# Joint 64x64 blocks in attention, and a ring of three PSUM banks in the forward transforms

### Which function is being tuned?

```python
def fourier_layer(v, W1, W2):                       # 4 layers, v: 16 images x 32 channels x 64 x 64
    x_ft = rfft2(v)
    out_ft[:, :, :12, :12]  = einsum('bixy,ioxy->boxy', x_ft[:, :, :12, :12], W1)
    out_ft[:, :, -12:, :12] = einsum('bixy,ioxy->boxy', x_ft[:, :, -12:, :12], W2)
    return irfft2(out_ft)
v = relu(batchnorm(fourier_layer(v) + conv1x1(v)))  # no relu after the last layer

def attention(src):                                 # 32 sequences x 192 tokens x 64
    q, k, v = src @ Wq.T + bq, src @ Wk.T + bk, src @ Wv.T + bv
    mask = (q[:, :, 0] != 0) & (k[:, :, 0] != 0)    # by row
    prob = softmax(where(mask, q @ k^T / 8, -1e9)); prob = where(mask, prob, 0)
    return (prob @ v) @ Wo.T + bo

h = concat([fourier_operator(x), txt], axis=1)
h = h + attention(layernorm(h))
h = h + slice_attention(layernorm(h))
h = h + recurrence(layernorm(h))
h = h + experts(layernorm(h))
```

### What was edited?

Forward transforms: the turns of V and of Y1 share three banks (0, 1, 4) in one order, and the two banks along y become 2 and 3, so that banks 5 to 7 hold only the transform along x. The wait for the XS copies of the group before moves from the turn of Y1 to the transform along x. Of the four Y1 copies of a group two go to VectorE. The XS copies are spread over the steps of the next group instead of its first three. The matmuls that only kept the clock, one a step at the end and six behind it, are gone. Attention: the two pairs of a turn share tiles, one pair on each half of the contraction rows; projections, scores, the turns of the probabilities, heads and the output projection are 64x64 blocks in four quadrants, and the probabilities are kept without zeros. Biases are added in copies, the output bias by GpSimd on H. The largest score enters the exponential as its bias, so that no centred copy is written. ScalarE takes one of the two copies of the turned probabilities. The mask is applied to the projected output. The steps of eight turns are put in order by given phases, no two pairs in lockstep. The recurrence is untouched.

The diff of the forward transforms, and behind it the new steps of attention (the lines that they replace are in the kernel above):

```diff
+    def ring(nq):
+        order = []
+        for t in range(NSUB * (nq + 1)):
+            q, s = divmod(t - NSUB, NSUB)
+            if t < NSUB * nq:
+                order.append((t, -1))
+            if q >= 0 and 3 <= s <= 5:
+                order.append((q, s - 3))
+        return order
+    def ring_bank(nq, entry):
+        return (0, 1, 4)[ring(nq).index(entry) % 3]
     def pe_forward(pe, n0, nq, source, first):
+        order = ring(nq)
+        def bank_free(entry):
+            e = order.index(entry)
+            if e >= 3:
+                t, g = order[e - 3]
+                if g < 0:
+                    pe.wait_ge(s_vb, NSUB * n0 + t + 1)
+                else:
+                    pe.wait_ge(s_t1, 3 * (n0 + t) + g + 1)
+            return (0, 1, 4)[e % 3]
         def turn(t):
             q, s = divmod(t, NSUB)
             if not first:
                 pe.wait_ge(s_v, NSUB * (n0 - 1) + t + 1)
-            if not first or t >= 3:
-                pe.wait_ge(s_vb, NSUB * n0 + t - 2)
+            bank = bank_free((t, -1))
             for j in range(4):
                 piece = slice(512 * s + P * j, 512 * s + P * (j + 1))
-                mm = pe.transpose(ps[:, t % 3, P * j:P * (j + 1)], source[:, q, piece], ident[:])
+                mm = pe.transpose(ps[:, bank, P * j:P * (j + 1)], source[:, q, piece], ident[:])
             mm.then_inc(s_tr, 1)
         def along_y(t):
             k = t % 2
             pe.wait_ge(s_vb, NSUB * n0 + t + 1)
-            if k == 0 and (not first or t >= 4):
-                pe.wait_ge(s_y1, NSUB // 2 * n0 + t // 2 - 1)
+            if k == 0 and t >= 4:
+                u = t // 2 - 2
+                pe.wait_ge(s_y1d if u % 4 >= 2 else s_y1, 2 * (n0 + u // 4) + u % 2 + 1)
             for j in range(4):
                 c = 48 * (4 * k + j)
                 for h in QUARTERS:
-                    mm = pe.matmul(ps[h, 3 + t // 2 % 2, c:c + 48], VB[t % 3][:, j, h], fy[:], start=True, stop=True)
+                    mm = pe.matmul(ps[h, 2 + t // 2 % 2, c:c + 48], VB[t % 3][:, j, h], fy[:], start=True, stop=True)
             mm.then_inc(s_f1, 1)
         def turn_y1(q, g):
             if g == 0:
-                pe.wait_ge(s_y1, NSUB // 2 * (n0 + q + 1))
-                if not first:
-                    pe.wait_ge(s_xa, (n0 + q + NQ - 1) * 8)
-                    pe.wait_ge(s_xd, (n0 + q + NQ - 1) * 8)
+                pe.wait_ge(s_y1, 2 * (n0 + q + 1))
+                pe.wait_ge(s_y1d, 2 * (n0 + q + 1))
+            bank = bank_free((q, g))
             for j in range(4):
-                mm = pe.transpose(ps[:, 5 + g, P * j:P * (j + 1)], Y1[:, 4 * g + j, :], ident[:])
+                mm = pe.transpose(ps[:, bank, P * j:P * (j + 1)], Y1[:, 4 * g + j, :], ident[:])
             mm.then_inc(s_t1p, 1)
         def along_x(q):
             pe.wait_ge(s_t1, (n0 + q + 1) * 3)
+            if not first:
+                pe.wait_ge(s_xa, (n0 + q + NQ - 1) * 8)
+                pe.wait_ge(s_xd, (n0 + q + NQ - 1) * 8)
             for j in range(KY):
                 for h in HALVES:
                     mm = pe.matmul(ps[h, 5 + j // 4, 96 * (j % 4):96 * (j % 4) + 96], T1[:, j, h], fx[:], start=True, stop=True)
@@ -265,12 +293,8 @@
                 along_y(t - 2)
             if q >= 0 and 3 <= s <= 5:
                 turn_y1(q, s - 3)
-            if t >= NSUB * nq + 2 and not first:
-                keep_clock(pe, 0, 1)
             if q >= 0 and s == 7:
                 along_x(q)
-        if not first:
-            keep_clock(pe, 0, 6)
...
+    XA, XD = (0, 2, 4, 5, 6, 7, 8, 8, 8), (0, 1, 3, 4, 5, 5, 6, 8, 8)
+    def xs_share(q, s, nq, done):
+        return slice(3 * s, 3 * s + 3) if q == nq - 1 else slice(done[s], done[s + 1])
...
@@ -298,20 +328,21 @@
             act.wait_ge(s_f1, NSUB * n0 + 2 * u + 2)
             if u % 4 == 0 and not first:
                 act.wait_ge(s_t1p, (n0 + u // 4) * 3)
-            src = ps[:, 3 + u % 2, 0:384].rearrange("p (t k m) -> p t k m", t=8, k=KY)
+            src = ps[:, 2 + u % 2, 0:384].rearrange("p (t k m) -> p t k m", t=8, k=KY)
             nc.scalar.activation(y1_view(u % 4), src, ACT.Copy).then_inc(s_y1, 1)
         def xs(q, part):
-            act.wait_ge(s_f2, n0 + q + 1)
+            if part.start == 0:
+                act.wait_ge(s_f2, n0 + q + 1)
             for b, h, c in xs_parts()[:8][part]:
                 xs_copy(act_copy, q, b, h, c).then_inc(s_xa, 1)
         for t in range(-4, NSUB * (nq + 1) + 3):
             if not first and t + 4 < NSUB * nq:
                 ready(t + 4)
-            if t >= 3 and t % 2 == 1 and (t - 3) // 2 < nq * NSUB // 2:
+            if t >= 3 and t % 2 == 1 and (t - 3) // 2 < nq * NSUB // 2 and (t - 3) // 2 % 4 < 2:
                 y1((t - 3) // 2)
             q, s = divmod(t - 2 * NSUB, NSUB)
-            if not first and q >= 0 and s < 3:
-                xs(q, slice(3 * s, 3 * s + 3))
+            if not first and q >= 0:
+                xs(q, xs_share(q, s, nq, XA))
     def dve_forward(dve, n0, nq, first):
         def vb(t):
@@ -319,25 +350,32 @@
             if t >= 3:
                 dve.wait_ge(s_f1, NSUB * n0 + t - 2)
-            nc.vector.tensor_copy(VB[t % 3].rearrange("p t n -> p (t n)"), ps[:, t % 3, :]).then_inc(s_vb, 1)
+            nc.vector.tensor_copy(VB[t % 3].rearrange("p t n -> p (t n)"), ps[:, ring_bank(nq, (t, -1)), :]).then_inc(s_vb, 1)
         def t1(q, g):
             dve.wait_ge(s_t1p, (n0 + q) * 3 + g + 1)
             if g == 0 and q:
                 dve.wait_ge(s_f2, n0 + q)
-            nc.vector.tensor_copy(T1[:, 4 * g:4 * g + 4, :].rearrange("p k n -> p (k n)"), ps[:, 5 + g, :]).then_inc(s_t1, 1)
+            nc.vector.tensor_copy(T1[:, 4 * g:4 * g + 4, :].rearrange("p k n -> p (k n)"), ps[:, ring_bank(nq, (q, g)), :]).then_inc(s_t1, 1)
+        def y1(u):
+            dve.wait_ge(s_f1, NSUB * n0 + 2 * u + 2)
+            src = ps[:, 2 + u % 2, 0:384].rearrange("p (t k m) -> p t k m", t=8, k=KY)
+            nc.vector.tensor_copy(y1_view(u % 4), src).then_inc(s_y1d, 1)
         def xs(q, part):
-            dve.wait_ge(s_f2, n0 + q + 1)
+            if part.start == 0:
+                dve.wait_ge(s_f2, n0 + q + 1)
             for b, h, c in xs_parts()[8:][part]:
                 xs_copy(nc.vector.tensor_copy, q, b, h, c).then_inc(s_xd, 1)
         for t in range(NSUB * (nq + 1) + 3):
             if t < NSUB * nq:
                 vb(t)
+            if t >= 3 and t % 2 == 1 and (t - 3) // 2 < nq * NSUB // 2 and (t - 3) // 2 % 4 >= 2:
+                y1((t - 3) // 2)
+            q, s = divmod(t - 2 * NSUB, NSUB)
+            if not first and q >= 0:
+                xs(q, xs_share(q, s, nq, XD))
             q, s = divmod(t - NSUB, NSUB)
-            if 0 <= q < nq and 4 <= s <= 6:
-                t1(q, s - 4)
-            q, s = divmod(t - 2 * NSUB, NSUB)
-            if not first and q >= 0 and s < 3:
-                xs(q, slice(3 * s, 3 * s + 3))
+            if 0 <= q < nq and 3 <= s <= 5:
+                t1(q, s - 3)
@@ -756,6 +794,23 @@
     return dict(vector=vector, scalar=scalar, gpsimd=gpsimd)
+def turns(s, nprep, period, steps, before=lambda eng: None):
+    def program(eng):
+        before(eng)
+        eng.wait_ge(s.loaded, 16 * s.n_loaded)
+        eng.wait_ge(s.prep, nprep)
+        for time, t, step in sorted(((period * t + phase, t, step) for t in range(TURNS) for phase, step in steps),
+                                    key=lambda entry: entry[0:2]):
+            step(eng, t)
+    return program
+def two(t, n, w=ROW):
+    return t[:, 2 * n * w:2 * (n + 1) * w]
 def attention(nc, ctx, work, m, d, nth):
...
+    def project_qk(pe, t):
+        pe.wait_ge(s.xt, t + 1)
+        if t:
+            pe.wait_ge(s.pt0, t)
         for j in range(2):
+            for r in HALVES:
+                mm = pe.matmul(ps[r, QB + j, 0:NC * P], wqk[r, D * j:D * (j + 1)], xt[r].rearrange("p c n -> p (c n)"), start=True, stop=True)
+        mm.then_inc(s.proj, 1)
+    def copy_q(act, t):
+        act.wait_ge(s.proj, t + 1)
+        nc.scalar.activation(qT[:].rearrange("p c n -> p (c n)"), ps[:, QB, 0:NC * P], ACT.Identity, bias=bqk[:, 0:1]).then_inc(s.q, 1)
+    def copy_k(dve, t):
+        dve.wait_ge(s.proj, t + 1)
+        nc.vector.tensor_scalar(kT[:].rearrange("p c n -> p (c n)"), ps[:, KB, 0:NC * P], bqk[:, 1:2], None, ALU.add).then_inc(s.k, 1)
+    def project_v(pe, t):
+        pe.wait_ge(s.xt, t + 1)
+        if t:
+            pe.wait_ge(s.free, t)
+        w = D + 3
         for c in range(NC):
+            for b, h in enumerate(HALVES):
+                for k, r in enumerate(HALVES):
+                    mm = pe.matmul(ps[h, VB + k, w * c:w * (c + 1)], xt[r, c, D * b:D * (b + 1)], wv[r], start=True, stop=True)
+        mm.then_inc(s.projv, 1)
+    def add_v(dve, t):
+        w = D + 3
+        dve.wait_ge(s.projv, t + 1)
```

(169 more changed lines are left out.)

74 lines of the change are left out of this document (17 added, 57 removed).

### What did one profiled run look like?

How to read it: one execution, slowest core, us unless ns; L and a number is a source line. 1 busy time by engine, 2 the same in 40 slices (tenths; PEclk the granted TensorE clock), 3 DMA queues, 4 the chain that set the end, 5 groups by cost and what they waited for, 6 DMA issues and landing times. The chain is left out here.

```text
span 2310.7 us, 67561 instructions
## 1 busy us (share of the span) xinstructions
PE 1883.0 (81%) x30239; PEld 1437.9 (62%) x30239; DVE 1491.8 (65%) x3290; ACT 1058.7 (46%) x1833; POOL 162.4 (7%) x106
## 2 busy tenths in 40 slices
PE   5699877898778987779938867886888888858996
PEld 3465665666656666666426656665776777746775
DVE  7656666566656666666544556775778888854543
ACT  5745766456655566555413324443334333312332
POOL 4000000000000000000010022221000000020000
PEclk8889989899888998889968979998989899957998
DMA  2100000100001000000030000000000000000001
GB/s 84 48 2 3 3 2 2 43 1 4 3 2 43 2 4 2 2 2 1 8 82 1 1 1 3 4 3 3 2 2 2 2 3 3 3 1 1 1 1 28
DMA packets 20632, 23.43 MB, mean 10 GB/s; under 512 B 16774, under 2 KB 18823, under 8 KB 19654
## 3 DMA queue, kind: packets, MB, share of 16 engines
q1 hardware_dynamic: 20344, 19.12, 3.0%
HBM read 17.01 MB, written 2.10 MB: 8 GB/s over the span
## 5 line engine op out<-in xcount | busy, mean ns | idle before, releaser
L573 ACT ACTIVATE fno_V<-ps,fno_wb_col 128x512 f32<-128x512 f32 x256 | 164.2, 687 | 211.8 <-DVE fno_XS L521 211.8
L521 DVE BATCH_NORM_STATS2 fno_XS<-ps 128x6 f32<-128x512 f32 x256 | 165.8, 689 | 132.9 <-PE ps L474 132.9
L322 DVE COPY fno_stage<-ps 128x512 f32<-128x512 f32 x200 | 137.7, 691 | 132.8 <-PE ps L229 128.1
L290 ACT ACTIVATE fno_XS<-ps 32x288 f32<-32x288 f32 x256 | 171.5, 670 | 44.5 <-PE ps L257 36.0
L287 DVE COPY fno_XS<-ps 32x288 f32<-32x288 f32 x256 | 171.7, 671 | 27.9 <-PE ps L257 17.9
L474 PEld LDWEIGHTS ps<-fno_iy,fno_XS 48*128 48x128 f32 x2048 | 124.5, 187 | 104.7 <-issue 104.7
L296 ACT ACTIVATE fno_V<-fno_V,fno_agg 128x512 f32<-128x512 f32 x192 | 148.3, 808 | 4.0 <-DVE fno_agg L557 2.6
L474 PE MATMUL ps<-fno_iy,fno_XS 48*128 48x128 f32 x2048 | 149.0, 285 | 0.0
L471 PE MATMUL ps<-fno_V,fno_conv 64*64 64x512 f32 x1024 | 140.4, 619 | 0.6
L229 PE MATMUL ps<-fno_ident,fno_V 128*128 128x128 f32 x768 | 135.4, 305 | 0.0
L250 PE MATMUL ps<-fno_ident,fno_stage 128*128 128x128 f32 x300 | 66.3, 362 | 79.7 <-DVE fno_XS L287 66.2
(11 more groups left out here) (377 smaller groups left out, 4004.5 us busy)
## 6 DMA issues: line engine op xcount, KB each, us to landing
fno_W<-in_modes SPq DMA_DIRECT2D x4, 2304.0 KB, 8.9
out<-H SPq DMA_DIRECT2D x6, 256.0 KB, 4.7
H<-in_txt SPq DMA_DIRECT2D x4, 256.0 KB, 5.2
fno_V<-in_grid SPq DMA_DIRECT2D x2, 336.0 KB
fno_XS<-in_x SPq DMA_DIRECT2D x1, 512.0 KB
fno_V<-in_lifts SPq DMA_DIRECT2D x1, 512.0 KB
image_tokens<-fno_XS SPq DMA_DIRECT2D x16, 32.0 KB
H<-image_tokens SPq DMA_DIRECT2D x2, 256.0 KB, 3.8
```

The costliest lines, as they stand in the source:

```text
L290: return nc.scalar.activation(dst, src, ACT.Copy)
L322: nc.vector.tensor_copy(VB[t % 3].rearrange("p t n -> p (t n)"), ps[:, t % 3, :]).then_inc(s_vb, 1)
L521: nc.vector.bn_stats(stats[:, unit(p, s, e), :], ps[:, 4 + 2 * (s % 2) + e, :]).then_inc(s_st, 1)
L573: act.activation(V[:, 2 * p + e, 512 * s:512 * (s + 1)], ps[:, 4 + 2 * (s % 2) + e, :], ACT.Identity, bias=wb_col[:]).then_inc(s_vw, 1)
```

### What were the times without the change?

| What | Value |
|---|---|
| Median of 3 runs | 2323.57 us |
| The profiled execution | 2312.45 us, span 2310.7 us |
| Busy over the span | TensorE 81%, VectorE 65%, ScalarE 46%, GpSimd 7% |
| Granted TensorE clock, mean of the span | 0.894 |
| A forward Y1 copy on ScalarE (L302, 128x384), mean | 479 ns |
| A forward T1 copy on VectorE (L327, 128x512), mean in 570 to 670 us | 680 ns |

### Did it help?

The kernel now needs 4.4% less time.

The kernel takes 2219.99 us in the median (2216.74 to 2226.96 in four runs) against 2323.25 us before, also the median of four: a ratio of 0.9564, 95% interval 0.9541 to 0.9587. It is faster by 103 us. The forecast was 2210 us. The profiled execution took 2216.74 us, against 2312.45 us before.

A forecast was written before the change was run, and what follows sets the result against it. Attention was taken as bound by TensorE, the forward transforms by waiting for XS copies. From 2323.6 us, 72 us for attention and 42 us for the transforms were subtracted: 2210 us, range 2165 to 2255.

The forecast's parts named there:

- 72 us for attention: Attention: eight turns of two pairs, going from about 20.6 to 10.5 us each, give back about 72 us.
- 42 for the Fourier operator: Forward transforms: about 1.75 us less in each of 24 groups of images, 42 us.
- Attention was held by TensorE: Attention: TensorE work of 13.5 us a turn, partly on half-zero tiles, falls to 5 to 6 us as 64x64 blocks.
- The chain that was left: Attention: output add, next v projection, probabilities, heads, division and output projection in a row, 10.5 us a turn with hand-overs.
- VectorE at 8.5 us behind: Attention: VectorE loses the copy of the zero halves and becomes the next limit at about 8.5 us.
- Its own 20.6 and 10.5 us: Attention: about 20.6 us a turn read from the earlier profile, and 10.5 us expected for the remaining ring.
- The forward transforms were held by a wait: Forward transforms: TensorE idle 18.4 us for XS copies before turning Y1, about 3.3 us a group; wait moves to x transform.
- 16 were forecast: Forward transforms: a group falls from about 17.8 to 16 us, with VectorE at 13.8 us and a 2 us bubble.
- VectorE's added Y1 copies: Forward transforms: half the Y1 copies go to VectorE, 2 x 0.48 us within its 13.8 us a group.
- The dropped clock-keeping matmuls should cost little: Both stages: removing the matmuls that only kept TensorE's clock should cost little; no size given.
- The slower outcome: Both stages: low granted clock makes blocks as slow as wide products, VectorE copies add 0.7 us a group: 2340 us, chance 0.03.

### Why was the prediction right, and which of its steps were off?

The measured 2220 us lie in the forecast range of 2165 to 2255 us, 10 us above the forecast itself. The two stages and what held each were named rightly; both gains were put too high, 72 us for attention where the profiles before and after show 65, and 42 for the Fourier operator where they show 32 (the medians, 103 us apart, leave about 38 for it).

**Attention was held by TensorE: right, and the main cause of the gain.** The forecast put the 128-wide work of the heads, projections, probabilities and scores at 13.5 us a turn of two pairs, and at 5 to 6 us as 64x64 blocks in four quadrants; they were busy 6.5 us. That the four quadrants work at once is what does it: with the very same products issued quadrant by quadrant the scores, probabilities and heads were busy 131.7 us in eight turns in place of 37.8, a turn took 23.8 us in place of 11.4, and the kernel 2318.5 us, as slow as before. Of that factor of 3.5 about 1.34 is, by an estimate, the granted clock, which fell from 0.86 to 0.64; about 2.6 is the order. The Trainium skill says the same in "TensorEngine Tiling (Array Packing)", section "Key Properties": tiles work independently, and different ones can load weights and multiply in parallel; the trace agrees with the factor above.

**The chain that was left: right in kind, with one link wrong.** A turn was forecast at 10.5 us, held by steps that wait for each other, with VectorE at 8.5 us behind. It was 11.4 us, with VectorE busy 33.9 of 50 us, or 7.7 us a turn. The forecast let the chain go from the sum into H through the next v projection to the turn of the probabilities. The trace after the change shows another link there:

```profile
1215.53 0.56 DVE L1036 TENSOR_TENSOR H<-H,att_y 128x384 f32<-128x384 f32 x1
...
1216.79 0.17 DVE L962 TENSOR_SCALAR att_low<-att_top 128x3 f32<-128x3 f32 x1
1216.88 0.58 DVE L933 TENSOR_TENSOR att_v<-ps,weights 128x402 f32<-128x402 f32 x1
1217.00 1.04 ACT L967 ACTIVATE att_pr<-ps,att_low 128x192 f32<-128x192 f32 x3 [0.89 <-DVE att_low L962]
...
1218.09 2.20 PE L979 MATMUL ps<-tok_ident,att_pr 64*64 64x64 f32 x72 [1.27 <-ACT att_pr L967]
```

v was ready at 1217.46 us, but TensorE waited for the second exponentials, which ended at 1218.04. Their largest scores stand behind the sum into H in VectorE's queue, so the chain closes through that queue and ScalarE, 0.6 us later than through v.

The turn is this short only because the order lets steps of neighbouring turns run side by side: with the same small products and the turns one after another a turn took 22.8 us and the kernel 2295.6 us, at a granted clock of 0.56 that is part of the loss. The forecast counted the order as given and did not price it.

**The sizes of attention.** The forecast wrote 72 us for eight turns. Its own 20.6 and 10.5 us make 81 over eight turns and 71 over the seven intervals between them; 11.4 us makes 64. So it was a slip in the sum, and luck, that the forecast did not stand some 9 us lower and farther off. Two terms were missing. One is the granted clock, 0.86 in the middle of attention: with products put into TensorE's waits it was 1.00 and a turn took 10.8 us. The other was not seen at all: GpSimd adds the output bias to all of H in one 6.65 us sum, and a 128x3 product of VectorE with a constant, from SBUF to SBUF, 0.17 us otherwise, took 6.5 us beside it and ended with it. With that sum cut to 64 columns the product took 0.21 us and the stretch from the operator's end to slice attention 156.3 us in place of 162.6; in the total that could not be told from no change.

**The forward transforms were held by a wait: right.** The turn of Y1 waited 26.4 us a layer for the copies to XS of the group before. The ring of banks lets the turn go on, and the wait stands ahead of the transform along x, shorter (19.6 us). A group went from 18.2 to 16.8 us in the mean of all layers, 16.2 in the shortest; 16 were forecast. With the wait and the shares of the copies alone put back a group took 18.5 us and the kernel 2257.6 us, 38 more. VectorE's added Y1 copies were priced at about 1 us a group; with all of them on ScalarE the kernel took 2221.5 us, no difference that can be measured.

**"The dropped clock-keeping matmuls should cost little": the step that failed.** With such products back in the forward transforms and put into attention as well, the kernel took 2203.1 us, 17 us less, and the operator ended at 1098.8 us in place of 1108.4 to 1117.7. The mixes, which follow the transforms, took 22.7 us as before the change, in place of up to 23.9, and a group of the transforms 16.0 to 16.6 us in place of 16.2 to 17.2. The three transforms, from their first relu to the first product of the mix, took 429.8 us together in place of 435.1 to 447.1 (470.8 before the change); the forecast had not looked at TensorE's pace there. How the 17 us divide between the two stages is read from single executions that differ by some 10 us in stages that nobody changed; the stages were not run apart, and the products in attention are new, not dropped ones.

**The slower outcome** was priced at 2340 us, for a low granted clock that would eat the gain of the blocks. The clock did fall, from 0.89 to 0.86 in the middle of attention with TensorE busy 34.8 of 50 us, but a turn still lost 9 us.

### What carries over to other kernels?

Small products pay on TensorE when neighbours in the queue stand in different quadrants: look at the loop order first, then at the shapes (the same products took 131.7 us in the one order and 37.8 in the other). When products shrink, ask next which steps are left in a row, the order of each engine's queue included, whether turns overlap enough to hide them, and what the granted clock does in the new idle time; a few products whose result nobody reads bought 0.8% here. A long GpSimd sum wants a place where VectorE has no small step with a constant from SBUF to SBUF to do: one of 0.17 us took 6.5 us here. And before a gain is divided between stages, look how far the stages that nobody changed move from one profile to the next: 940.6 to 953.2 us here.

### What did the runs show that was not expected?

In attention the granted clock fell while TensorE was busier: with the 64x64 products issued quadrant by quadrant it was busy 98 of 110 us at a clock of 0.64, against 34.8 of 50 us at 0.86 with four quadrants at once and 44.2 of 50 us at 1.00 with full 128x128 products between. So the busy share of a row did not tell the clock here, and an order of products that costs time can cost clock as well. No run here separates the reason.

In these traces the bias sum on GpSimd stopped one kind of VectorE instruction only. In the run with clock-keeping products the 6.70 us sum lay over a copy and a product that read PSUM, at their usual 0.76 and 0.56 us, and held only a 128x6 comparison with a constant from SBUF to SBUF, to 0.91 us, until it ended. The Trainium skill tells in "SBUF — State Buffer", section "SBUF: two separate sides", that the two engines share a pair of ports as an exclusive lock for a whole instruction, taken by some forms of VectorE instruction; the 6.5 us, which end with the sum, agree.
